# Edge sums of a graph layer kept feature-major: the one-hot matrix moves, the messages stand in TensorE

**Profile.** One profiled execution on the slowest core, in us unless ns is written; L12 is line 12 of the kernel. 1 busy time (PEld: TensorE's weight loads), 2 busy tenths in 40 slices (PEclk: granted clock), 3 DMA queues, 4 the chain that ended last, 5 costly groups with the idle time before them and its releaser, 6 DMA issues. The chain is left out here.

```text
span 5690.8 us, 77820 instructions
## 1 busy us (share of the span) xinstructions
PE 3907.4 (69%) x16120; PEld 3044.7 (54%) x16121; DVE 2066.0 (36%) x5417; ACT 1935.9 (34%) x4772; POOL 3004.5 (53%) x2633
## 2 busy tenths in 40 slices
PE   2666666666577599999765565667555556664798
PEld 2555555555475488888544444446344445453665
DVE  5444444455456511111422222234422222336333
ACT  2222222223243222222243333333633333336422
POOL 2888888888800022222047777774277777760000
PEclk9777788888886799999777878888777787886699
DMA  6666666666640355555323333331233333320000
GB/s 225 88 88 88 88 89 88 88 88 88 82 145 0 132 181 191 177 192 177 124 89 101 102 102 102 101 101 50 85 101 101 102 101 102 102 79 0 15 22 19
DMA packets 353879, 568.89 MB, mean 100 GB/s; under 512 B 61598, under 2 KB 274460, under 8 KB 350993
## 3 DMA queue, kind: packets, MB, share of 16 engines
q0 software_dynamic: 198720, 337.81, 29.4%
q1 hardware_dynamic: 150820, 226.00, 12.1%
q10 hardware_dynamic: 4268, 4.30, 0.2%
HBM read 404.84 MB, written 163.07 MB: 100 GB/s over the span
## 5 line engine op out<-in xcount | busy, mean ns | idle before, releaser
L638 POOL DMA_INDIRECT T<-h_rows,segment_sum_idx x1568 | 1546.0, 986 | 727.3 <-issue 395.0
L674 PE MATMUL bank<-T 128*128 128x256 f32 x3904 | 1239.2, 481 | 811.8 <-PEq L69 811.1
L674 PEld LDWEIGHTS bank<-T 128*128 128x128 f32 x3904 | 916.3, 244 | 1134.1 <-issue 974.1
L392 POOL DMA_INDIRECT node_sums<-T,scattered_sum_idx x784 | 1214.3, 1549 | 343.8 <-issue 218.2
L654 ACT ACTIVATE T<-T,segment_sum_edge 128x256 f32<-128x256 f32 x1568 | 667.9, 496 | 1180.0 <-DMA T<-h_rows,segment_sum_idx 1180.0
L463 PE MATMUL bank<-X,T 128*128 x1952 | 631.9, 481 | 103.5 <-PEq L69 100.3
L457 PE MATMUL bank<-T 128*128 128x128 f32 x1952 | 342.2, 331 | 418.5 <-PEq L69 418.3
L701 DVE TENSOR_TENSOR A<-A,bank 128x256 f32 x488 | 205.2, 421 | 1110.0 <-DVEq L69 1109.8
L463 PEld LDWEIGHTS bank<-X,T 128*128 128x128 f32 x1952 | 462.8, 249 | 203.3 <-issue 125.9
L457 PEld LDWEIGHTS bank<-T 128*128 128x128 f32 x1952 | 300.7, 233 | 431.0 <-issue 426.6
L498 DVE SCALAR_TENSOR_TENSOR T<-T,edges,not_after 128x128 f32<-128x128 int16 x784 | 223.8, 348 | 543.9 <-DVEq L69 499.4
(11 more groups left out here) (285 smaller groups left out, 4759.2 us busy)
## 6 DMA issues: line engine op xcount, KB each, us to landing
T<-in_L_ffn_W SPq DMA_DIRECT2D x52, 1024.0 KB
A<-in_L_ffn_W SPq DMA_DIRECT2D x52, 1024.0 KB, 8.6
T<-src_lanes SPq DMA_DIRECT2D x196, 128.0 KB, 3.2
T<-h_rows,segment_sum_idx POOLq DMA_INDIRECT x1568, 2.7
node_sums<-A SPq DMA_DIRECT2D x3, 6528.0 KB, 33.5
A<-node_sums SPq DMA_DIRECT2D x36, 512.0 KB, 5.2
h_rows<-A SPq DMA_DIRECT2D x50, 256.0 KB, 2.1
node_sums<-T,scattered_sum_idx POOLq DMA_INDIRECT x784, 3.8
```

The source lines that it names most:

```text
L392: pool.indirect_dma_start(c.sum_dram[at % COPIES], bass.IndirectOffsetOnAxis(ap=idx[:, h % LR, j:j + 1], axis=0), msg[:, h % LR * G + j, : ...
L638: pool.indirect_dma_start(msg[:, h * G + j, :], None, c.h_dram, bass.IndirectOffsetOnAxis(ap=idx[:, h, j:j + 1], axis=0)).then_inc(landed[ ...
L674: mm = pe.matmul(acc[s][:, 0:D], hot[:, s, j, :], msg[:, h * G + j, :], start=(j == 0), stop=(j == G - 1))
```

**Old kernel.**

| | us |
|---|---|
| median of 3 runs | 5695.61 |
| lowest, highest | 5695.45, 5719.21 |
| profiled execution | 5692.53 |
| its span | 5690.8 |
| first `segment_sum`, gathers | 2895.7 to 3906.2 |
| first `aggregate_product`, TensorE's first to last record | 3919.0 to 3978.0 |
| second `segment_sum`, gathers | 4074.2 to 5086.7 |
| second `aggregate_product`, TensorE's first to last record | 5099.5 to 5157.1 |

**Computes.**

```python
edge_index = jnp.stack([src, dst])
x = x + _L0_gnn_ref(_layernorm(x), src, dst, edge_weight, ...)   # edge sums, two products with batch norm
x = x + _L0_ffn_ref(_layernorm(x)[None], ...)[0]                 # 8 experts, top 2 of them per node
x = x + _L1_gnn_ref(_layernorm(x), edge_index, edge_weight, ...)
x = x + _L1_ffn_ref(_layernorm(x)[None], ...)[0]                 # shared and gated small MLPs
```

```python
def _hconv(x, src, dst, ew, w1, b1, w2, b2, g, b):
    h = jax.nn.relu(x @ w1 + b1)
    msg = ew[:, None] * h[src]
    agg = jax.ops.segment_sum(msg, dst, num_segments=x.shape[0])
    h = agg @ w2 + b2
    return jax.nn.relu(_bn(h, g, b))          # batch norm over the nodes

h = _hconv(x, src, dst, hyperedge_weight, c1_w1, c1_b1, c1_w2, c1_b2, c1_g, c1_b)
h = jax.nn.relu(_bn(h, bn1_g, bn1_b))
h = _hconv(h, src, dst, hyperedge_weight, c2_w1, c2_b1, c2_w2, c2_b2, c2_g, c2_b)
h = _bn(h, bn2_g, bn2_b)
return jax.nn.relu(h + residual)
```

**Change tried.** In `segment_sum` the two operands of the products change places: 128 features of `msg` stand, the one-hot matrix moves, and the bank gets 128 features by 128 nodes, once for each half of the features. So there are 8 matmuls with 128 moving columns where there were 4 with 256. The sums are added up in `T`, with features on the partitions; `msg` and `hot` move to `A`, and `T` is cleared instead of `A`. In `aggregate_product` GpSimd's copies, TensorE's transposes and VectorE's copies go, with their semaphores and buffers, and TensorE's product reads `T` as it stands.

```diff
 def segment_sum
-        free = flat(c.T)
+        free = flat(c.A)
         msg = carve(free, 0, (RING * G, D))
         hot = carve(free, RING * G * D, (3, G, P))
...
             def products(h, s):
                 take(pe, hot_ready[s])
-                for j in range(G):
-                    mm = pe.matmul(acc[s][:, 0:D], hot[:, s, j, :], msg[:, h * G + j, :],
-                                   start=(j == 0), stop=(j == G - 1))
+                for k in range(KD):
+                    for j in range(G):
+                        mm = pe.matmul(acc[s][:, k * P:(k + 1) * P], msg[:, h * G + j, k * P:(k + 1) * P], hot[:, s, j, :],
+                                       start=(j == 0), stop=(j == G - 1))
                 mm.then_inc(summed[s], 1)
...
             def add(b, s):
                 take(dve, summed[s])
-                chain(dve, dve.tensor_tensor(tile_at(c.A, b), tile_at(c.A, b), acc[s][:, 0:D], ALU.add), v)
+                cols = c.T[:, :, bass.ds(b * P, P)]
+                chain(dve, dve.tensor_tensor(cols, cols, acc[s][:, 0:D].rearrange("p (k n) -> p k n", k=KD), ALU.add), v)
...
-            chain(dve, dve.memset(c.A[:], 0.0), zero)
+            chain(dve, dve.memset(c.T[:], 0.0), zero)

 def aggregate_product
-        @block.gpsimd
-        def _(pool):
-            def rows(j, s):
-                take(pool, row_free[s])
-                pool.tensor_copy(row[s][:], c.A[:, bass.ds(j * 2, 2), :]).then_inc(row_ready[s], 1)
-            blocks(pool, rows)
...
         @block.tensor
         def _(pe):
-            def turn_rows(s):
-                take(pe, row_ready[s])
-                turn_to_cols(pe, c, row[s], turn[s]).then_inc(turned[s], 1)
-
             def product(j, s):
-                take(pe, in_t)
                 take(pe, out_free[s])
                 product_cols(pe, w, cols_block(c, j), out[s]).then_inc(prod[s], 1)
 
             pe.wait_ge(w_in, 16)
-            ahead(pe, turn_rows, product)
+            blocks(pe, product)
 
         @block.vector
         def _(dve):
-            def copy(j, s):
-                take(dve, turned[s])
-                dve.sem_inc(row_free[s], 1)
-                dve.tensor_copy(cols_block(c, j), turn[s][:].rearrange("p (k n) -> p k n", k=KD)).then_inc(in_t, 1)
...
-            copy(0, 0)
-            copy(1, 1)
-            with dve.Fori(0, NJ // 2 - 1) as q:
-                copy(q * 2 + 2, 0)
-                stat(q * 2, BLK)
-                copy(q * 2 + 3, 1)
-                stat(q * 2 + 1, BLK)
-            copy(NJ - 1, 0)
-            stat(NJ - 3, BLK)
-            stat(NJ - 2, BLK)
+            with dve.Fori(0, NJ - 1) as j:
+                stat(j, BLK)
             chain(dve, stat(NJ - 1, LAST), v)
```

More of the change, by code:

```diff
@@ L949, in run @@
     def run(block, sb, sem):
-        w, row = sb("w", [P, KD, D]), [sb(f"row{s}", [P, 2, D]) for s in range(2)]
+        w = sb("w", [P, KD, D])
         stats, agg = sb("stats", [P, KD, NJ, 6]), sb("agg", [P, KD, 2])
-        turn, out = c.ps[0:2], c.ps[2:4]
+        out = c.ps[2:4]
         w_in, v, go, done, kept, stored = (sem(n) for n in ("w_in", "v", "go", "done", "kept", "stored"))
-        row_ready, row_free = pair(sem, "row_ready"), pair(sem, "row_free")
-        turned, in_t, prod, out_free = pair(sem, "turned"), sem("in_t"), pair(sem, "prod"), pair(sem, "out_free")
+        prod, out_free = pair(sem, "prod"), pair(sem, "out_free")
         @block.sync
```

**Outcome.** New time over old: 0.9943, so faster.

| | us |
|---|---|
| before, median of 6 runs (3 of them new) | 5700.65 (5695.45 to 5719.21) |
| after, median of 6 runs | 5670.39 (5663.62 to 5676.89) |
| ratio after to before | 0.9943, 95% interval 0.9928 to 0.9959 |
| profiled execution after, and its span | 5663.62, 5661.9 |

The forecast was 5671 us, 0.43% less; measured is 0.57% less, with an interval from 0.41% to 0.72%. The spans of the two profiled executions differ by 28.9 us.

A forecast was written before the change was run, and what follows sets the result against it. GpSimd's gathers were taken to bound `segment_sum`, TensorE `aggregate_product`. -24.2 + 0.3 = -23.9 us took the profiled 5692.5 to 5668.6; with 3.1 us for the median, 5671 us, 0.43% less, range 5653 to 5688 us.

The forecast's parts named there:

- `aggregate_product`: 25 products back to back, 1.73 us each at full clock, 46.2 us per stage; gain 12.8 and 11.4, together 24.2 us.
- the low stretch: Low TensorE clock at the opening of `aggregate_product`, taken as 5.5 us, with products at twice 1.73 us.
- The products: In `segment_sum`, 16 records of 0.11 us, 1.76 us per product against 1.73 before, hidden beside the gathers.
- The tail: In `segment_sum`, only the last product after the last gather shows: 0.15 us added per stage, 0.3 in all.
- 854 us of low-clock work: In `segment_sum`, all 244 products at 3.5 us, the low level, claimed to stay hidden beside 1007 us of gathers.
- The weight loads: In `segment_sum`, twice as many loads, claimed hidden behind the matmuls: 0.11 us per record with its load.
- the third rival: Unhidden full-array loads make TensorE bound `segment_sum`: 5.66 us per product, 1382 us per stage, time near 6420 us; chance 0.04.
- The adds: In `segment_sum`, 244 per stage on VectorE, 420 ns each as before, holding up no gather; cost taken as 0.
- The hold-ups: In `segment_sum`, VectorE comparisons lengthen gathers, about 27 us per stage; the change in this was taken as 0.
- the end of 9 us per stage: In `segment_sum`, a third of the 27 us by which comparisons lengthen gathers, allowed as change either way.
- The rival that counts on them: In `segment_sum`, shifted comparisons meet gathers less often: a third less, 18 us in all, 5653 us; chance 0.13.
- ScalarE's pace: In `aggregate_product`, a bank's round of 3.44 us against 3.46 sets the pace; half the gain goes, 5683 us; chance 0.16.

The follow-up runs named there:

- the repetition: The changed kernel run a second time with no edit: 5677.83 us, ratio 0.9969 to the kernel before.
- the doubled products: The changed kernel with every product of `segment_sum` run twice into the same bank: 5755.12 us, ratio 1.0108 to the kernel before.
- the lengthened round: The changed kernel with one more ScalarE activation of 128 x 256 per block in `aggregate_product`, before the bank's return: 5688.94 us in one run.

**Why the prediction was right, point by point.**

- **`aggregate_product`: right.** 1.73 us per block, 46.3 and 46.1 us against 46.2 worked out, a gain of 24.2 us against 24.2. Without the new sums it is still the whole gain. The agreement within 0.2 us is partly luck: the low stretch lasted 5.6 us here against 5.5 taken, but 3.2 us in the repetition's first stage, which took 45.1.
- **The products: right.** 0.11 us per record with its load, no wait in the ring. The tail was put at +0.15 us per stage: from the last gather to TensorE's first record it was 0.2 and 0.5 us longer, and in the repetition 0.4 and 1.2 us shorter. The last product took 2.0 to 3.5 us in these four stages, by its clock, so the term is too small to be seen. The sentence that 854 us of low-clock work hide beside 1007 us was too easy, as the doubled products show with 886 us that did not quite fit. It was not put to the test, because the granted clock was higher where the work was denser: 0.79 in the first quarter of the stage, 0.89 in the last, 0.95 and 0.97 with the products doubled.
- **The weight loads: right, against the rule.** The rule named with the third rival (the Trainium skill, "TensorE: Matmul & The Clock Gate", Part 3, The mechanism), taken by itself, would have full-array loads stand between matmuls. 224 such pairs in 25.43 us disagree. The prediction left out that the same section also lets a load into a background weight buffer go ahead of running matmuls, which these pairs do not contradict.
- **The adds: right.** 420 ns, no gather held up.
- **The hold-ups: right to take 0, and the end of 9 us per stage was wide enough.** They fell by 5 and 3 us in the profiled run and came back in the next. The rival that counts on them is no effect of the change.
- **ScalarE's pace: right.** 3.44 us worked out from four single handovers; the lengthened round gives 3.45.
- **The size.** 30 us by the two medians, 32 by the ratio, 18 in the repetition, 24 by the stages. Only the last comes from the stages in which the work changed; a stage that the change does not touch moves by 10 us and more from run to run. That the median of 5670.4 meets the forecast of 5671 within 1 us is luck: the forecast was counted from a median before of 5695.6, which six runs put at 5700.7.

**What to carry to other kernels.**

Move a turning to where it is free: an operand order that delivers the next stage's layout cost nothing here, where another engine bounds the stage, and the gain is the turning engine's time in the next stage. Before counting on idle time, look at the densest stretch of the stage and not at its mean, and work out the round of each buffer: here one fitted by 0.02 us. And look at what lengthens single instructions of the bounding engine: some 35 ns on each of 1568 gathers were worth twice the change.

**What was not expected of the hardware.**

The comparisons on VectorE, with two SBUF operands, lengthen GpSimd's gathers by 30 to 40 ns in the mean; one operand in a bank removes that, 50 to 56 us of gathers in all (1005.3 and 1009.1 us, in the repetition 1010.6 and 1010.0, against 982.3 twice), at no cost on VectorE (692 against 695 ns). The prediction had counted the hold-up and not asked what in the comparison caused it.
